# Residual sum by an accumulating DMA, and layer-norm statistics on ScalarE, in a two-layer kernel

## The edit

The product s * g is formed in two halves of 512 columns, the first behind the scaling of unit (H, b = 2) of the tile before, the second behind that of (H, b = 0); the whole product used to stand ahead of the latter. x is added by a DMA on GpSimd's queue with `accum_op=add`, straight from `xin` into the product; the loads into `xr` and `r_x` are gone. The statistics of 16 tiles of the first layer norm and of the first 14 of the second are taken on ScalarE: sum, negative mean, sum of squared differences, root; VectorE keeps the reciprocal and one product. The load of s moves ahead of the unit's transpose.

```diff
 def sp_program(e):
-        def xr_load(t):
-            wt(e, "x1_full", t)
-            e.dma_start(out=xr[:], in_=pin["xin"][128 * t:128 * (t + 1), :]).then_inc(sm("xr_ld"), 16)
...
-            e.dma_start(out=r_tile(t)[:], in_=pin["xin"][128 * t:128 * (t + 1), :]).then_inc(sm("tx_ld"), 16)
...
+            if kind == "H" and b == 2 and a >= 4 and a - 2 < TL:
+                s_next(a - 4)
             unit_io(i)
...
             if kind == "H" and b == 2 and a >= 4:
-                if a - 2 < TL:
-                    s_next(a - 4)
                 zT_load(a - 4)
 def act_program(e):
+        def ln_sums(x, junk, nm, i):
+            total, nmean, squares, eps, sd = (mv[:, k:k + 1] for k in range(3, 8))
+            if acc[0] == 0:
+                e.wait_ge(sm("fill"), 9)
+            acc_step(e.activation(out=junk, in_=x, func=AF.Copy, accum_out=total))
+            acc_step(e.activation(out=nmean, in_=total, func=AF.Copy, scale=-1.0 / D))
+            acc_step(e.activation(out=junk, in_=x, func=AF.Square, bias=nmean, accum_out=squares))
+            e.activation(out=sd, in_=squares, func=AF.Sqrt, scale=1.0 / D, bias=eps).then_inc(sm(nm + "_sd"), 1)
...
             if t + 1 < NT:
-                ln_sqrt("ln0", t + 1, 128)
+                e.wait_ge(sm("x_ld%d" % ((t + 1) % 2)), 16 * ((t + 1) // 2 + 1))
+                e.wait_ge(sm("ln0_b"), t + 1)
+                wt(e, "xnT_tx", 16 * (t + 1))
+                ln_sums(XB[(t + 1) % 2], xnbf[:], "ln0", t + 1)
             unit_big(ua[0])
...
             if kind == "H" and a >= 3 and b == 2:
-                ln_sqrt("ln1", a - 3, 128)
+                t = a - 3
+                e.wait_ge(sm("x1_full"), 16 * (t + 1))
+                wt(e, "ln1_b", t + 1 if t > 0 else 0)
+                wt(e, "xn1_st%d" % (t % 2), 16 * (t // 2))
+                ln_sums(s_tile(t)[:], b_tile(t)[:], "ln1", t)
 def dve_program(e):
         for t in range(NT):
             ua = units_of(t)
-            if t + 1 < NT:
-                e.wait_ge(sm("x_ld%d" % ((t + 1) % 2)), 16 * ((t + 1) // 2 + 1))
-                wt(e, "ln0_b", t + 1)
-                ln_stats(XB[(t + 1) % 2], 128, "ln0")
             unit_step(ua[0])
             if t + 1 < NT:
-                ln_finish(128, t + 1, "ln0", t + 1)
+                sums_finish(t + 1, "ln0", t + 1)
...
             unit_step(i)
-            if kind == "H" and 3 <= a < NT - 1 and b == 2:
-                ln1_stats(a - 3)
             if kind == "H" and a >= 4 and b == 0:
                 ln1_finish(a - 4)
 def pool_program(e):
-        def x1_out(t):
-            sb = s_tile(t)
-            e.wait_ge(sm("g_full"), 2 * (t + 1))
...
-            e.tensor_tensor(out=sb[:], in0=sb[:], in1=g_tile(t)[:], op=ALU.mult).then_inc(sm("x1_mul"), 1)
-            e.wait_ge(sm("x1_mul"), t + 1)
-            if t < TL:
-                e.wait_ge(sm("xr_ld"), 16 * (t + 1))
-            e.tensor_tensor(out=sb[:], in0=sb[:], in1=r_tile(t)[:], op=ALU.add).then_inc(sm("x1_full"), 1)
+        def x1_half(t, n):
+            sb, cols = s_tile(t), slice(512 * n, 512 * (n + 1))
+            e.wait_ge(sm("g_full"), 2 * t + n + 1)
...
+            e.tensor_tensor(out=sb[:, cols], in0=sb[:, cols], in1=g_tile(t)[:, cols],
+                            op=ALU.mult).then_inc(sm("x1_mul"), 1)
+
+        def x1_add(t):
+            e.wait_ge(sm("x1_mul"), 2 * (t + 1))
+            if t >= 1:
+                e.wait_ge(sm("x1_full"), 16 * t)
+            e.dma_start(out=s_tile(t)[:], in_=pin["xin"][128 * t:128 * (t + 1), :],
+                        accum_op=ALU.add).then_inc(sm("x1_full"), 16)
...
-            if kind == "H" and b == 0 and a >= 3:
-                x1_out(a - 3)
             if (kind, a, b) == ("H", NT - 1, 1):
                 x1_out(NT - 3)
             unit_scale(i)
+            if kind == "H" and b == 2 and 2 <= a < NT - 1:
+                x1_half(a - 2, 0)
+            if kind == "H" and b == 0 and a >= 3:
+                x1_half(a - 3, 1)
+                x1_add(a - 3)
```

More of the change, by code:

```diff
@@ L112, in build_program @@
     bn6 = alloc("all", "ln_bn6", (128, 12))
-    mv = alloc("all", "ln_mv", (128, 2))
+    mv = alloc("all", "ln_mv", (128, 8))
     var = alloc("all", "ln_var", (128, 1))
@@ L174, in build_program @@
     s_b = [alloc("B", "s_b%d" % i, (128, D)) for i in range(2)]
-    xr = alloc("B", "xr", (128, D))
     xb1 = [alloc("B", "xb1_%d" % i, (128, D), BF16) for i in range(2)]
@@ L183, in build_program @@
     s_x = [alloc("T", "s_x%d" % i, (128, D)) for i in range(3)]
-    r_x = [alloc("T", "r_x%d" % i, (128, D)) for i in range(3)]
     b_x = [alloc("T", "b_x%d" % i, (128, D), BF16) for i in range(3)]
@@ L276, in s_tile @@
         return s_b[t % 2] if t < TL else s_x[t - TL]
-    def r_tile(t):
-        return xr if t < TL else r_x[t - TL]
     def b_tile(t):
@@ L416, in s_load @@
             e.dma_start(out=s_b[t % 2][:], in_=s_scr[128 * t:128 * (t + 1), :]).then_inc(sm("s_ld%d" % (t % 2)), 16)
-        def xr_load(t):
-            wt(e, "x1_full", t)
-            e.dma_start(out=xr[:], in_=pin["xin"][128 * t:128 * (t + 1), :]).then_inc(sm("xr_ld"), 16)
         def x1_store(t):
-            e.wait_ge(sm("x1_full"), t + 1)
+            e.wait_ge(sm("x1_full"), 16 * (t + 1))
             e.dma_start(out=x1_scr[128 * t:128 * (t + 1), :], in_=s_tile(t)[:]).then_inc(sm("x1_st%d" % (t % 2)), 16)
@@ L489, in sp_program @@
         s_load(1)
-        xr_load(0)
         vt = [(a, b) for b in range(3) for a in range(KC)]
@@ L513, in sp_program @@
                             in_=wgT[:, 0:3 * D].rearrange("p (b d) -> p b d", d=D)).then_inc(sm("xs_fill"), 16)
-            if kind == "H" and b == 1 and 3 <= a < TL + 2:
-                xr_load(a - 2)
             if kind == "H" and b == 1 and a >= 4:
@@ L582, in ln_sqrt, with acc_step @@
         def ln_sqrt(nm, i, p):
-            e.wait_ge(sm(nm + "_var"), i + 1)
+            e.wait_ge(sm(nm + "_var"), i + 1 - (TRT + 1 if nm == "ln1" else 0))
             e.activation(out=var[0:p, :], in_=var[0:p, :], func=AF.Sqrt).then_inc(sm(nm + "_sd"), 1)
+        acc = [0]
+        def acc_step(ins):
+            ins.then_inc(sm("ln_acc"), 1)
+            acc[0] += 1
+            e.wait_ge(sm("ln_acc"), acc[0])
+        def ln_sums(x, junk, nm, i):
[6 more added lines that the diff above has]
+            e.activation(out=sd, in_=squares, func=AF.Sqrt, scale=1.0 / D, bias=eps).then_inc(sm(nm + "_sd"), 1)
         def x_norm(t):
@@ L698, in d_out @@
                 if t < NT - 2:
-                    wt(e, "x1_mul", t)
+                    wt(e, "x1_mul", 2 * (t - 1) + n + 1)
                 e.activation(out=g_tile(t)[:, 512 * n:512 * (n + 1)], in_=pp[d_bank(t) + n][:],
@@ L875, in dve_program @@
         e.memset(bblk[:], 0.0).then_inc(sm("fill"), 1)
+        e.memset(mv[:, 6:7], 1e-5).then_inc(sm("fill"), 1)
         stat = [0]
+        fin = [0]
         step = [0]
@@ L888, in ln_stats @@
             e.wait_ge(sm("ln_bn"), 2 * stat[0])
-            e.bn_aggr(out=mv[0:p, :], in_=bn6[0:p, 0:12]).then_inc(sm("ln_mv"), 1)
+            e.bn_aggr(out=mv[0:p, 0:2], in_=bn6[0:p, 0:12]).then_inc(sm("ln_mv"), 1)
             e.wait_ge(sm("ln_mv"), stat[0])
@@ L897, in ln_finish @@
             e.reciprocal(out=a, in_=var[0:p, :]).then_inc(sm("ln_a"), 1)
-            e.wait_ge(sm("ln_a"), stat[0])
+            fin[0] += 1
+            e.wait_ge(sm("ln_a"), fin[0])
             e.tensor_scalar(out=b, in0=mv[0:p, 0:1], scalar1=a, scalar2=-1.0, op0=ALU.mult,
@@ L901, in ln_finish, with sums_finish @@
             return a, b
+        def sums_finish(slot, nm, i):
+            a, b = ln_ab[:, 2 * slot:2 * slot + 1], ln_ab[:, 2 * slot + 1:2 * slot + 2]
+            e.wait_ge(sm(nm + "_sd"), i + 1)
+            e.reciprocal(out=a, in_=mv[:, 7:8]).then_inc(sm("ln_a"), 1)
+            fin[0] += 1
+            e.wait_ge(sm("ln_a"), fin[0])
+            e.tensor_scalar(out=b, in0=mv[:, 4:5], scalar1=a, scalar2=None, op0=ALU.mult).then_inc(sm(nm + "_b"), 1)
         def unit_norm(i):
@@ L982, in ln1_stats @@
         def ln1_stats(t):
-            e.wait_ge(sm("x1_full"), t + 1)
-            wt(e, "ln1_b", t + 1 if t > 0 else 0)
+            e.wait_ge(sm("x1_full"), 16 * (t + 1))
+            e.wait_ge(sm("ln1_b"), t + 1)
             ln_stats(s_tile(t), 128, "ln1")
         def ln1_finish(t):
-            a, b = ln_finish(128, t, "ln1", t)
+            if t <= TRT:
+                sums_finish(t, "ln1", t)
+            else:
+                ln_finish(128, t, "ln1", t)
             if t == 0:
@@ L1010, in dve_program @@
         for t in range(TRT, NT):
-            ln1_stats(t)
+            if t > TRT:
+                ln1_stats(t)
             ln1_finish(t)
@@ L1018, in dve_program @@
         e.memset(zz[:], 0.0).then_inc(sm("c_fill"), 1)
-        e.memset(rawi[0][:, 0:3], 0.0).then_inc(sm("i_head0"), 1)
-        e.memset(rawf[0][:, 0:3], 0.0).then_inc(sm("f_head0"), 1)
+        e.memset(rawi[0][:, 0:3], 0.0).then_inc(sm("head0"), 1)
```

(18 more changed lines are left out.)

## The computation

```python
# --- layer 0 (recurrent) ---
xn = _layernorm(x, axis=-1)      # (x - mean) / sqrt(var + 1e-5)
s = _L0_attn_ref(xn, ...)        # q, k projections, l2norm per head, low-rank score, output projection
g = _silu(_L0_ffn_ref(xn, ...))  # three linears, both operands quantized to FP4 in blocks of 16
x = x + s * g
# --- layer 1 (recurrent) ---
xn = _layernorm(x, axis=-1)
...
```

## Baseline

| | before |
|---|---|
| time, median of 3 | 1809.27 us |
| profiled execution, its time / span of its slowest core | 1811.6 / 1810.0 us |
| VectorE busy, whole span | 1301.1 us (72%) |
| TensorE busy, whole span | 1218.6 us (67%) |
| ScalarE / GpSimd busy, whole span | 754.0 / 496.8 us |
| 310 to 500 us (attention): VectorE, ScalarE, TensorE, GpSimd busy of 190 us | 164.92, 110.96, 102.18, 49.27 us |
| 850 to 1000 us (gate/up/down): the same, of 150 us | 132.84, 56.89, 133.06, 60.07 us |
| DMA engines busy in these stretches | 0.86, 0.81 |
| mean of one VectorE pass of the quantizer, L928 / L935 | 1.298 / 1.319 us |
| load of xin for the residual, issue to landing (median) | 5.4 us |

### Profiler output for the unedited kernel

The page is one execution under the profiler, slowest core; times in us unless marked ns, Lnnn a source line. Parts: engine busy times, 40 slices in busy tenths (PEclk is TensorE's granted clock), DMA queues, the critical chain, the costliest instruction groups (busy, mean ns, idle before and its releaser), DMA issues.

```text
span 1810.0 us, 22769 instructions; the slowest of 8 cores (1773.1 to 1810.0 us)
## 1 busy us (share of the span) xinstructions
PE 1218.6 (67%) x5827; PEld 552.6 (31%) x5827; DVE 1301.1 (72%) x1759; ACT 754.0 (42%) x1593; POOL 496.8 (27%) x341
## 2 busy tenths in 40 slices
PE   1046546654551868899898889974469998955548
PEld 0022222222220334444344344431124343422223
DVE  6689999998783685988888888847374343448953
ACT  2155665666551222333334333343243444436730
POOL 2122222222221122334333543445400000012226
PEclk9977678777775889999999999987689999988769
DMA  9757777779985595686789688889935565675548
GB/s 187 169 140 163 167 178 176 179 169 207 197 182 142 92 151 98 146 159 145 163 178 165 140 170 156 200 256 311 305 96 140 128 155 125 164 230 163 181 129 269
DMA packets 341042, 310.88 MB, mean 172 GB/s; under 512 B 270236, under 2 KB 278828, under 8 KB 339572
## 3 DMA queue, kind: packets, MB, share of 16 engines
q1 hardware_dynamic: 314164, 210.82, 50.1%
q0 software_dynamic: 15520, 78.15, 19.4%
q10 hardware_dynamic: 11232, 20.45, 3.4%
HBM read 197.25 MB, written 108.27 MB: 169 GB/s over the span
## 4 chain that ended last, share of the span: by engine, by line
PE 31%; DVE 30%; issue 18%; DMA 8%; SPq 4%; ACT 4%; another core or an unknown queue 3%; DVEq 1%; POOL 1%; ACTq 0%; POOLq 0%
DVE ubuf L935 7%; PE pp L1565 6%; DVE uam L920 6%; PE pp L1422 5%; PE pp L1424 5%; PE pp L1519 5%; PE pp L1443 4%; PE pp L1606 3%; DVE uam L926 3%; DVE usc L923 2%; SPq L502 2%; DMA ubuf<-wg_nat 2%; DVE ci L1035 2%; DMA ubuf<-wd_nat 2%
## 5 line engine op out<-in xcount | busy, mean ns | idle before, releaser
L1212 POOL TENSOR_TENSOR ubig<-ubig,usc 128x1024 bf16<-128x1024 bf16 (+1 forms) x136 | 260.7, 1917 | 717.5 <-DVE ubig L938 717.5
L1422 PE MATMUL pp<-wgT,xqT 128*128 128x512 bf16 (+1 forms) x816 | 305.8, 383 | 83.0 <-DVE ubuf L915 57.8
L1424 PE MATMUL pp<-wuT,xqT 128*128 128x512 bf16 (+1 forms) x816 | 304.4, 382 | 0.0
L1519 PE MATMUL pp<-xn1T,wim 128*128 128x512 bf16 (+1 forms) x896 | 210.8, 392 | 136.1 <-ACT slg L793 95.9
L579 ACT ACTIVATE ubig<-ubuf 128x1024 bf16<-128x1024 f32 (+1 forms) x136 | 142.9, 1051 | 310.8 <-DVE ubuf L928 255.2
L1350 PE MATMUL pp<-bias,sel 65*128 65x512 bf16 x102 | 45.8, 449 | 271.0 <-ACT qn_bf L636 161.4
L920 DVE TENSOR_REDUCE uam<-ubuf 128x64 f32<-128x1024 f32 (+1 forms) x136 | 157.8, 1161 | 68.9 <-DMA ubuf<-wg_nat 22.6
L1443 PE MATMUL pp<-wdT,hqT 128*128 128x512 bf16 x748 | 177.5, 392 | 19.9 <-DMA wdT<-wdq_d 13.7
L928 DVE TENSOR_TENSOR ubuf<-ubuf,uam 128x1024 f32<-128x1024 f32 (+1 forms) x136 | 176.6, 1298 | 14.5 <-DVE uam L926 0.5
L935 DVE SCALAR_TENSOR_TENSOR ubuf<-ubig,ubuf 128x1024 f32<-128x1024 bf16 (+1 forms) x136 | 179.3, 1319 | 5.6 <-ACT ubig L579 5.6
L938 DVE SCALAR_TENSOR_TENSOR ubig<-ubig,ubuf 128x1024 bf16<-128x1024 bf16 (+1 forms) x136 | 165.0, 1213 | 14.5 <-DVE ubuf L935 0.5
(11 more groups left out here) (201 smaller groups left out, 1874.8 us busy)
## 6 DMA issues: line engine op xcount, KB each, us to landing
ys_d<-ysh ACTq DMA_DIRECT2D x78, 256.0 KB, 3.5
xbuf<-xin SPq DMA_DIRECT2D x34, 512.0 KB, 5.9
weE_d<-WeE POOLq DMA_DIRECT2D x32, 512.0 KB, 6.3
wec<-weE_d POOLq DMA_DIRECT2D x8, 2048.0 KB
ubuf<-wg_nat SPq DMA_DIRECT2D x22, 512.0 KB, 4.0
ubuf<-wu_nat SPq DMA_DIRECT2D x22, 512.0 KB, 3.9
xs_d<-wgT SPq DMA_DIRECT2D x13, 768.0 KB, 5.1
s_scr<-s_t SPq DMA_DIRECT2D x17, 512.0 KB, 4.7
```

The lines of the kernel that those rows point to most:

```text
L1212: e.tensor_tensor(out=out, in0=out, in1=each16(usc[r], nb), op=ALU.mult).then_inc(sm("u_full"), 1)
L1422: e.matmul(pp[2 * (s % 3)][:, 0:n], lhs, wgT[:, IFF * k + o:IFF * k + o + n], start=(k == 0), stop=(k == KC - 1))
L1424: ins = e.matmul(pp[2 * (s % 3) + 1][:, 0:n], lhs, wuT[:, IFF * k + o:IFF * k + o + n], start=(k == 0), stop=(k == KC - 1))
L1519: ins = e.matmul(pp[bank][:, 0:gn], wim[q % 4][:, 128 * c:128 * (c + 1)], xn1T[:, TP * c + go:TP * c + go + gn], start=(c == 0), stop=(c = ...
```

## Measured

The kernel now needs 2.6% less time.

| | before | changed |
|---|---|---|
| time, median of 4 | 1812.27 us | 1767.84 us |
| ratio to before | | 0.9736, 95% interval 0.9682 to 0.9789 |
| span of the profiled execution, slowest core | 1810.0 us (core 7) | 1754.3 us (core 4) |
| median over the cores: start to first gate matmul (attention) | 590.2 us | 580.3 us |
| first to last gate matmul (gate/up/down) | 567.4 us | 519.1 us |

The change is faster, by 2.6%. One of each kernel's four executions was a slow one, 1854.32 and 1865.2 us; the medians contain it, and the ratio goes by the other three. The last three lines of the table are read on every core of one profiled execution, from the start of the first and the last weight load for the gate matmul (`wgT,xqT`); they place the gain: 9.9 us in attention, 48.3 us in the gate/up/down stage, 5.5 us lost behind it.

The account below looks back on a forecast made before the run. TensorE was taken to set the gate/up/down pace, held up by VectorE once per tile; VectorE was 87% busy in attention. Gains of 35 and 15 us less 5 us lost gave 45 us, 1809 to 1764 us, range 1726 to 1803.

Parts of the forecast that it names:

- Which passes collide: Gate/up/down stage: GpSimd's two float32 passes, 2.80 and 2.34 us, slow VectorE's passes to 2.82 and 2.94 us against about 1.3.
- TensorE's wait: Gate/up/down stage: of TensorE's 3.85 us wait per tile for VectorE's product, 2.5 us won over 14 tiles, 35 us.
- the slower matmuls behind each wait: Gate/up/down stage: behind such a stall a matmul shows 0.63 us where its neighbours show 0.38 us; no separate gain given.
- one term for the add gone, the product moved and the statistics off VectorE: Gate/up/down stage: all three together win 2.5 us per tile, 35 us over 14 tiles.
- Attention: Attention stage: statistics cost VectorE 1.87 us in each of 16 tiles, 30 us; half counts, 15 us won.
- The end of the stage: End of gate/up/down: last tiles wait for the residual DMA to land, and statistics pass over the row twice; 5 us lost.
- The forecast of the other side: Gate/up/down stage: DMA queues behind casts, ScalarE waits, TensorE waits 3 us more per tile; 1850 us, chance of slower 0.06.

## Afterwards

### Why the prediction was right, and what it had too small

**Main cause.** Before, GpSimd formed x + s * g in two float32 passes of 2.3 to 2.8 us per tile beside VectorE's quantizer. VectorE's passes beside them, and beside GpSimd's scaling that they pushed back, took 2.8 to 2.9 us instead of 1.2, its product came late, and TensorE, which sets the pace of the gate/up/down stage, stood idle 3.75 us per tile. Replacing the add by an accumulating DMA removes one of the passes. With that add put back on GpSimd, and all else as changed, the stage took 566.4 us, against 519.1 us changed and 567.4 us before. With the DMA kept and a GpSimd pass of the same shape, on data that nobody uses, put beside it, the stage took 554.8 us. So three quarters of the add's cost (35.7 of 47.3 us) is the pass itself, not the data it fetches, nor the later x1, for which no engine waited there; the other quarter wasn't taken apart.

That one engine stretches the other is shown by the pairs: VectorE's pass with two SBUF inputs took 1.21 us alone, 2.91 us beside the 2.63 us pass that nobody needs and 3.37 us beside the 3.08 us add. In both pairs, and in the two of one tile of the kernel before, VectorE's pass ends 1.08 or 1.09 us behind GpSimd's: it looks held until GpSimd's ends, rather than run at a lower rate. The Trainium skill, SBUF — State Buffer, section "Who interferes with whom", states that a VectorE instruction with two inputs in SBUF contends with a GpSimd instruction that reads SBUF, and that an instruction of the kind that reduces does not. The traces agree with both: the pairs above have two inputs, and in the changed kernel VectorE's reduction took its usual 1.21 us within a GpSimd product of 1.81 us. The two inputs aren't all: a small tensor_scalar with one input tensor took 1.83 us beside GpSimd's scaling, where 0.20 us is usual.

**Which passes collide (the forecast read both slow passes of VectorE, 2.82 and 2.94 us, as lying beside the product and the add).** The first does. The second starts at 859.61 us, after the add has ended at 858.60 us, and lies beside the scaling (858.56 us, 2.91 us). In the changed kernel's tile the scaling stands ahead of the second half of the product and meets only that small tensor_scalar. With the product put back ahead of the scaling, and the DMA kept, two of VectorE's passes took 2.30 and 2.10 us beside the product, and the stage 537.8 us instead of 519.1 us.

**TensorE's wait (forecast: 2.5 of 3.85 us per tile won, 14 tiles, 35 us).** The wait fell from 3.75 to 1.30 us per tile on one core, so 2.45 us. The direction and the mechanism held; that the size did so well is partly luck, as the 2.5 us was taken and not worked out. But the stage won 48 us, and on that core 47.7 of its 49.7 us lie in 11 periods, not 14. What the forecast named and didn't price is the slower matmuls behind each wait. The rows show 83 of 786 gate and up matmuls starting 0.43 us apart instead of 0.22 us in ten tiles before, all within 5.5 us behind such a wait, and none of 899 after. 8.3 matmuls times 0.21 us is 1.75 us per tile. 2.45 and 1.75 make 4.2 us of the 4.34 us by which a tile's period fell (34.57 to 30.23 us). The granted clock of the stretch rose from 0.94 to 1.00. (The forecast's 0.63 and 0.38 us are such a slow and a fast matmul; its own rows show the slow one alone, and the fast one is in the trace, at 860.53 us on core 7, ahead of the wait.)

Over the eight kernels (the two, and the six with one part or more put back or added) the two go together: mean waits of 1.30, 1.66, 1.70, 1.85, 2.33, 2.96, 3.38 and 3.75 us have 0, 7, 17, 23, 32, 48, 64 and 83 such matmuls. The Trainium skill, TensorE: Matmul & The Clock Gate, section "HAM oscillation — how this bites in real kernels", warns of idle gaps between bursts that drop the clock; the traces agree, and how short a gap can do so goes by the traces: with the second layer norm's statistics back on VectorE no such wait from 700 to 1040 us was over 2.7 us, and 17 matmuls were slow.

**How the parts share it (forecast: one term for the add gone, the product moved and the statistics off VectorE).** They don't add up. Undone one at a time they cost 47.3 us (the add), 18.7 us (the product behind the scaling, split) and 10.9 us (the statistics), 77 us against 48.3 us for all three together. The DMA add without the other two won 25.1 us; the other two without the DMA add won 1 us. They all feed the same wait of TensorE. The load of s, moved ahead as well, was never put back alone.

**Attention (forecast: half of 30 us, 15 us).** The first gate matmul came 9.9 us earlier, and 11.5 us later again when only the first layer norm's statistics went back. The direction and the reason held, the share was a third and not a half. ScalarE's statistics, 3 us per tile as forecast, made VectorE wait for ScalarE's squares, 16.2 us in the stage where it is 8.7 us with the statistics back on VectorE; what else took the rest of the 30 us wasn't found.

**The end of the stage (forecast: 5 us lost).** The rest of the kernel took 5.5 us longer (634.1 to 639.6 us). On core 4, from the weight load of the last gate matmul (1158.8 before, 1099.9 us after) to the last tile's statistics (1199.08 and 1145.46 us) it is 40.3 and 45.6 us, 5.3 us more. The row of the changed kernel shows who was waited for:

```profile
1137.84 0.91 POOL L1247 DMA_DIRECT2D s_x<-xin  x1 [0.60 <-POOL s_x L1240]
...
1145.46 0.69 DVE L897 BATCH_NORM_STATS2 ln_bn<-s_x 128x6 f32<-128x512 f32 x1 [5.18 <-DMA s_x<-xin]
```

From the issue of the DMA to the statistics are 7.6 us, where GpSimd's add took 2.34 us. With the add back on GpSimd the rest took 631.8 us. Kernels with the DMA differ there by as much as 5 us (635.0 to 640.3 us), so the size is good to a few us only. The Trainium skill, DMA: Bandwidth & Descriptors, section "SWDGE vs HWDGE vs iDMA", states that a DMA that accumulates has to be issued from GpSimd, so it stays in that engine's order. Here GpSimd does issue it, and the issue took 0.91 us of it; that no other engine could, no run here shows.

**The sum.** 1764 us was forecast (1726 to 1803) and 1767.84 us measured; the gate/up/down stage gave 13 us more than forecast and attention 5 us less, so errors cancelled in part, and the closeness of the sum is luck to that extent. The forecast of the other side, TensorE waiting for the DMA behind the casts, did not come: from 700 to 1130 us ScalarE waited on core 4 for that DMA 4 times, 11.9 us in all and 10.4 of them once, and TensorE's list of waits has none for ScalarE. That one wait lies behind the last gate matmul (issue at 1103.80, end of the wait at 1116.25 us) and also kept GpSimd idle for 5.0 us: a long wait for this DMA did come, but at the end of the stage and not in it.

### What to carry to other kernels

Read the duration of one engine's passes beside the other's, not the busy share: GpSimd was only 40% busy in this stage, and one pass of it, 2.3 to 3.1 us long, cost 3.4 us per tile (47 us in 14 tiles). Here elementwise work on GpSimd was worth giving to the DMA that fetches the operand where TensorE waited for VectorE, and not at the end of the stage, where the DMA's landing was waited for (some 5 us lost). Where such a pass has to stay, look at which pass of VectorE it meets: its place alone was worth 18.7 us. When TensorE waits, price the wait and the slow matmuls behind it: here 2.45 and 1.75 us per tile.

### What the runs showed of the hardware

- A wait of TensorE of 3.75 us per tile was followed by 8.3 matmuls at the lower of its two clock levels, one of 1.30 us by none. Of 4.34 us per tile, 1.75 us were clock (83 slow matmuls in ten tiles, 0.21 us each).
- One GpSimd pass of float32, 128x1024, took 3.08 us where a pass of VectorE was still running at its start (2.34 us where none of that size was, though VectorE's next pass then took 2.82 us). It stretched VectorE's next pass by 2.16 us, which ended 1.08 us behind it, and TensorE waited 2.18 us more.
- A VectorE pass with two inputs took 1.21 us alone and 2.91, 2.94 and 3.37 us beside GpSimd passes of 2.63, 2.91 and 3.08 us; a reduction kept its 1.21 us.
- A GpSimd pass whose result nobody reads cost 35.7 us of 519 us.
